# A conditioned transformer block on one core: a rebuilt start, reordered passes, a third MLP buffer, and the high parts of the score operands stacked from GpSimd's queue

## The chip, the core and the metric

The kernel runs on one core of a Trainium2 chip. The core has five engines with queues of their own: TensorE (PE, with its weight loads shown as PEld), VectorE (DVE), ScalarE (ACT), GpSimd (POOL) and SyncE (SP), which here only issues DMAs. They meet at semaphores. The metric is the device time of one launch in microseconds (us), the median over runs.

## What is computed

Eight sequences of 256 tokens with 288 features pass one transformer block whose scales, shifts and gates come from a condition vector per sequence:

```python
mod = swish(c) @ w_mod + b_mod
sh_msa, sc_msa, g_msa, sh_mlp, sc_mlp, g_mlp = split(mod, 6)
xn = ln(x) * (1 + sc_msa) + sh_msa
q, k, v = (xn @ w_qkv + b_qkv)            # 16 heads of 18
q, k = ln(q) * g_q, ln(k) * g_k
o = softmax(q @ k.T * 18 ** -0.5) @ v
x = x + g_msa * (o @ w_proj + b_proj)
xn2 = ln(x) * (1 + sc_mlp) + sh_mlp
x = x + g_mlp * (gelu(xn2 @ w1 + b1) @ w2 + b2)
```

All is float32. Each wide product is made of three rounded ones: high by high, high by low and low by high part, where the high part is a rounded copy written by ScalarE and the low part is the rest, subtracted by VectorE.

## The kernel before

The program is written out by hand, one instruction stream per engine, with no scheduler: the order in each stream and the semaphores are all that sets the order of work. It has a filling part and then a loop `p` over the eight sequences.

**Filling.** SP loads the condition, `x` of the first sequences, `w_mod` in two pieces and the weights. PE multiplies the condition by `w_mod` (`mod_product`, L358): for sequences 0 and 1 in a form broadcast over 128 partitions, which gives their scale and shift rows at once (read by ACT in `first_scale`), and for all sequences as 8 rows (`mod_rows_product`), which ACT reads into `mod_rows`. Once all six kinds are read and `gated_b2` is made, SP writes `mod_rows` to `mod_scratch` in HBM, waits for that, and from then on each sequence's scale, shift and gate rows are loaded from there. DVE centres `w_qkv` over heads' features, ACT and DVE split the weights, and PE makes q, k, v of sequences 0 and 1 (`qkv`).

**The layer norms.** `ln_statistics`, `ln_variance`, then on GpSimd one small power, `ln_power` (L340), that gives 1/sqrt, while DVE does `ln_scale`; `ln_shift` needs both. Then PE transposes (`ln_transpose`, L380 and L382), ACT rounds (`ln_high`), DVE subtracts (`ln_low`). `which` is 0 for the norm before q, k, v and 1 for the one before the MLP.

**Stacking.** After q and k are normalised and transposed (`qk_transpose`, L404), ACT writes their high parts (`qk_high`, semaphore `s_qkh`) and DVE the low parts (`qk_low`, `s_qkl`) into `qk_parts`, in three steps. The score products want high and low parts on top of each other in one tile of 55 rows per head pair, so 18 DMAs, six for each of three blocks of heads, copy them from `qk_parts` to `qkT` (`stack_rows`, L211): two for each of three bands. All 18 are issued by SP, after the last `qk_low`.

**The loop.** In step `p` PE makes scores of head pairs `u` = 0 to 7 (`scores`, L417), ACT takes the exponential of each, PE multiplies by v (`values`, L429), and between them PE makes q, k, v of sequence `p`+2, the q and k transposes of `p`+1, and after the attention's own transposes (`attn_transpose`, L440) the projection of `p` and the MLP of `m` = `p`-1: `up` in five units (L372), gelu on ACT (L702), the low part by DVE (`split_hidden`, L947), `down` (L476). Units 3 and 4 of `down` are made in the next step between scores 1 and 2. `hidden`, `hid_hi` and `hid_lo` have two buffers each. PSUM banks are shared: bank 2 and 3 hold scores of even `u` and the transposes of norm 0, bank 6 and 7 hold scores 1 and the transposes of norm 1. So the first score of a step waits for norm 0's `ln_low`, and the second for norm 1's.

## Time and profile before

| | us |
|---|---|
| median of 3 runs | 365.02 (363.7 to 366.19) |
| the profiled execution | 365.78 |
| its span, first to last instruction | 364.0 |
| PE busy | 308.9 |
| DVE busy | 227.8 |
| ACT busy | 206.5 |
| GpSimd busy | 15.9 |

The profile gives busy time by engine, the clock that TensorE was granted (tenths of full speed), what the DMA engines moved, and the chain of work that ended last. A row of the timeline says when an instruction began, how long it took, its engine and line, what it writes and reads, and in square brackets how long its engine was idle before it and what ended that.

### The profile page before, as it was taken

The page shows a single profiled execution, that of the slowest core. Times are in us where ns is not written, and L with a number is a line of the kernel's source. Part 1 is how long each engine was busy: PE and PEld are TensorE (multiplying, and loading weights), DVE is VectorE, ACT ScalarE, POOL GpSimd, SP SyncE. Part 2 cuts the span into 40 slices and gives each one's busy share as a digit, 9 for nine tenths or more (in the row PEclk, how much of TensorE's full clock was granted, in tenths as well). Part 3 has the DMA queues.
Part 4 walks back from the last instruction along what each step waited for, and adds up shares of the span by engine and source line. Part 5 has one row for each costly group of instructions (what it writes and reads, how often), then busy time and mean ns, then how long its engine had stood idle before and what let it go on. Part 6 is the DMA issues. An engine that isn't in the chain of part 4 may idle for free.

```text
span 364.0 us, 6479 instructions
## 1 busy us (share of the span) xinstructions
PE 308.9 (85%) x2404; PEld 254.4 (70%) x2404; DVE 227.8 (63%) x552; ACT 206.5 (57%) x349; POOL 15.9 (4%) x30
## 2 busy tenths in 40 slices
PE   0948953996299999999999999999999889979995
PEld 0617542665166997699769976997699679759995
DVE  3464856049784877587758775877376768336532
ACT  6061541695358448844884488448844973764331
POOL 4000000000000000000000000000000000000000
PEclk9997995698659999999999999999999999999999
DMA  7980015674440446144603551145014514520010
GB/s 186 241 253 1 2 28 173 167 249 126 131 128 2 108 136 157 36 107 129 165 32 78 137 154 34 43 133 163 32 44 137 156 34 131 163 75 2 1 50 32
DMA packets 21194, 37.82 MB, mean 104 GB/s; under 512 B 3024, under 2 KB 13754, under 8 KB 21160
## 3 DMA queue, kind: packets, MB, share of 16 engines
q1 hardware_dynamic: 21160, 37.37, 37.1%
q8 instruction: 21, 0.34, 0.4%
q14 instruction: 13, 0.11, 0.1%
HBM read 19.01 MB, written 2.42 MB: 59 GB/s over the span
## 4 chain that ended last, share of the span: by engine, by line
PE 73%; DVE 9%; ACT 6%; issue 6%; DMA 4%; SPq 2%; DVEq 0%; ACTq 0%
PE psum L372 29%; PE psum L476 16%; PE psum L429 9%; PE psum L417 6%; PE psum L358 5%; PE psum L404 2%; PE psum L440 2%; PE psum L380 2%; DMA raw_mod<-in_b_mod 2%; ACT prob L686 1%; DMA qkT<-qk_parts 1%; SPq L211 1%; DVE qk_parts L899 1%; PE psum L382 1%; DVE o_lo L921 1%
## 5 line engine op out<-in xcount | busy, mean ns | idle before, releaser
L686 ACT ACTIVATE prob<-psum 128x1024 f32<-128x1024 f32 x64 | 62.6, 1020 | 13.2 <-PE psum L417 12.2
L702 ACT ACTIVATE hidden<-psum 128x512 f32<-128x512 f32 (+1 forms) x40 | 21.7, 543 | 46.8 <-PE psum L372 46.8
L476 PE MATMUL psum<-w_hi,hid_hi 128*128 128x288 f32 x144 | 43.4, 301 | 0.4 <-DVE hid_lo L947 0.3
L907 DVE COPY attn<-psum 128x256 f32<-128x256 f32 x32 | 13.5, 423 | 47.4 <-PE psum L429 47.1
L476 PE MATMUL psum<-w_hi,hid_lo 128*128 128x288 f32 x144 | 42.6, 296 | 0.0
L476 PE MATMUL psum<-w_lo,hid_hi 128*128 128x288 f32 x144 | 42.5, 295 | 0.0
L947 DVE TENSOR_TENSOR hid_lo<-hidden,hid_hi 128x512 fp32r<-128x512 f32 (+1 forms) x40 | 25.4, 636 | 21.5 <-ACT hid_hi L702 20.6
L417 PE MATMUL psum<-qkT 55*128 55x256 f32 x256 | 30.4, 342 | 9.2 <-DVE xs_tail_mlp L857 5.1
L429 PE MATMUL psum<-prob,v_ext 128*32 128x256 f32 x512 | 36.0, 401 | 1.3 <-ACT prob L686 1.2
L417 PEld LDWEIGHTS psum<-qkT 55*128 55x128 f32 x256 | 20.2, 205 | 23.7 <-issue 12.8
L372 PE MATMUL psum<-xs_hi_mlp,w_hi 128*128 128x256 f32 x144 | 30.9, 296 | 0.0
L372 PE MATMUL psum<-xs_lo_mlp,w_hi 128*128 128x256 f32 x144 | 28.9, 282 | 0.0
L372 PE MATMUL psum<-xs_hi_mlp,w_lo 128*128 128x256 f32 x144 | 28.7, 280 | 0.0
L476 PEld LDWEIGHTS psum<-w_hi,hid_hi 128*128 128x128 f32 x144 | 27.2, 189 | 1.6 <-issue 0.5
L372 PE MATMUL psum<-w_hi,xs_hi_qkv 128*128 128x432 f32 x64 | 22.2, 430 | 6.9 <-DVE xs_tail_qkv L857 6.8
L476 PEld LDWEIGHTS psum<-w_lo,hid_hi 128*128 128x128 f32 x144 | 27.2, 189 | 0.0
L476 PEld LDWEIGHTS psum<-w_hi,hid_lo 128*128 128x128 f32 x144 | 27.1, 188 | 0.0
L358 PE MATMUL psum<-raw_mod,silu 96*8 96x288 f32 (+3 forms) x60 | 18.6, 473 | 8.8 <-DMA raw_mod<-in_b_mod 8.8
L429 PEld LDWEIGHTS psum<-prob,v_ext 128*32 128x32 f32 x512 | 13.7, 112 | 14.6 <-issue 5.7
L372 PEld LDWEIGHTS psum<-xs_hi_mlp,w_hi 128*128 128x128 f32 x144 | 22.3, 190 | 0.2
L372 PEld LDWEIGHTS psum<-xs_hi_mlp,w_lo 128*128 128x128 f32 x144 | 22.0, 188 | 0.0
L372 PEld LDWEIGHTS psum<-xs_lo_mlp,w_hi 128*128 128x128 f32 x144 | 22.0, 188 | 0.0
(133 smaller groups left out, 629.3 us busy)
## 6 DMA issues: line engine op xcount, KB each, us to landing
qkT<-qk_parts SPq DMA_DIRECT2D x144, 108.0 KB
x_ln<-in_x SPq DMA_DIRECT2D x8, 288.0 KB, 4.2
gate<-mod_scratch SPq DMA_DIRECT2D x16, 144.0 KB, 3.9
x_res<-in_x SPq DMA_DIRECT2D x8, 288.0 KB, 4.3
scale_rows_mlp<-mod_scratch SPq DMA_DIRECT2D x8, 288.0 KB, 4.5
out<-y SPq DMA_DIRECT2D x8, 288.0 KB, 2.2
scale_rows_qkv<-mod_scratch SPq DMA_DIRECT2D x6, 288.0 KB, 3.6
raw_mod<-in_w_mod SPq DMA_DIRECT2D x1, 1296.0 KB
```

The source lines that it names most:

```text
L358: last = nc.tensor.matmul(dst, lhs(k, rows), raw_mod[0:rows, k, kind * H:(kind + 1) * H], start=(k == 0), stop=(k == 2))
L372: last = nc.tensor.matmul(dst, lhsT, rhs, start=(n == 0), stop=(n == len(terms) - 1))
L380: nc.tensor.transpose(psum[:, two, j * SEQ + t * P:j * SEQ + (t + 1) * P], z[which][:, t, j * P:(j + 1) * P], ident[:, :])
L404: last = nc.tensor.transpose(psum[0:rows, qk_bank(n, i), at * SEQ + t * P:at * SEQ + (t + 1) * P], qk_norm[n % 2][:, t, col:col + rows], i ...
L417: last = nc.tensor.matmul(psum[:, two + j, kt * SEQ:(kt + 1) * SEQ], qkT[rows, u // BLOCKS, 1, u % BLOCKS, kt * P:(kt + 1) * P], qkT[rows, ...
L429: last = nc.tensor.matmul(psum[32 * c:32 * c + 32, 4 + g % 2, 0:SEQ], v_ext[p % 3][:, kt, 4 * g + c, :], prob[:, u % 4, j * 2 * SEQ + kt * ...
L440: last = nc.tensor.transpose(psum[:, t, g * P:(g + 1) * P], attn[:, g, t * P:(t + 1) * P], ident[:, :])
L476: last = nc.tensor.matmul(psum[:, t, 0:H], a[:, i % 2, tok], w[:, f, :], start=(f == 0 and n == 0), stop=(f == FT - 1 and n == 2))
L686: nc.scalar.activation(prob[:, u % 4, :].rearrange("p (c n) -> p c n", c=2), psum[:, score_bank(u):score_bank(u) + 2, :], ACT.Exp).then_in ...
L702: last = nc.scalar.activation(dst[:, i % 2, 0:n], psum[:, 4 + i % 2, 0:n], ACT.Gelu_apprx_tanh)
L907: nc.vector.tensor_copy(attn[:, g, :], psum[:, 4 + g % 2, 0:SEQ]).then_inc(s_attn, 1)
L947: nc.vector.tensor_tensor(hid_lo[:, i % 2, 0:n], hidden[:, i % 2, 0:n], hid_hi[:, i % 2, 0:n], ALU.subtract).then_inc(s_hs, 1)
```

## The change

**Filling.** Only sequence 0's scale rows come from the wide product; those of 1 and 2 are made by a product of one column of `ident` with `mod_rows` (`row_product`), which has 8 rows of depth. `w_mod` is loaded ahead of `x`. The mod products of kinds 2, 3 stand ahead of the first q, k, v, those of kinds 4, 5 behind the last one. DVE centres `w_qkv` by halves, and ACT rounds and DVE splits by halves. `x`'s split parts of sequence 1 have tiles of their own. The stacking of sequence 0 no longer stands behind the store of `mod_rows`, and `w1` is rounded in the filling.

**GpSimd.** The two DMAs of each block that copy only high parts (band 0) are issued from GpSimd's queue for every sequence, as soon as `qk_high` is done; SP issues the other 12. In the queue they stand ahead of a power of the layer norms: ahead of that of sequence 2 in the filling, of that of sequence 3 in step 0, and of norm 1's in each later step.

**The loop.** `ln_transpose(1, 0)` moves from the end of step 0 into step 1. In each step `ln_transpose(0, p + 3)` moves ahead of the projection, the last q and k transposes behind `values(p, 3)`, and `ln_transpose(1, p)` behind `up` 4 and `down` 2. `hidden` and its parts have three buffers, the split `x` of the MLP one in place of two.

```diff
-STACKED = 96
 ROWS = 7
+HBUFS = 3
+STACK_SPLIT = 8
 O_BANK, QK_BANK = 6, 2
...
+        def score_bank(p, u):
+            return 6 if u == 1 and p != 1 else 2 if u % 2 == 0 else 0
 
         def qkv_bank(n, t):
...
-                    stack_rows(sp, s_stk[k], k, 0, Q_HI, K_HI)
+                    if n >= STACK_SPLIT:
+                        stack_rows(sp, s_stk[k], k, 0, Q_HI, K_HI)
 
             def store(m):
...
+            load_mod(slice(0, 2 * H), s_mod1)
             load_x(0)
-            load_mod(slice(0, 2 * H), s_mod1)
...
             load_weights("w1")
+            stack(0)
+            load_x(3)
             sp.wait_ge(s_rows, 6)
             sp.wait_ge(s_gb2, 1)
             sp.dma_start(mod_scratch[:, :, :], mod_rows[:, :, :]).then_inc(s_stored, 16)
+            sp.dma_start(raw_w2[:, :, :], w2.rearrange("(k p) n -> p k n", p=P)).then_inc(s_w2raw, 16)
             sp.wait_ge(s_stored, 16)
-            load_scale(0, 2)
-            load_x(3)
-            stack(0)
-            sp.dma_start(raw_w2[:, :, :], w2.rearrange("(k p) n -> p k n", p=P)).then_inc(s_w2raw, 16)
             load_scale(0, 3)
+            load_scale(1, 0)
+            load_residual(0)
             load_x(4)
...
+                if p == 0:
+                    stack(p + 1)
                 if p + 4 < SEQS:
                     load_scale(0, p + 4)
                 if p + 5 < SEQS:
                     load_x(p + 5)
+                if 0 < p < SEQS - 1:
+                    stack(p + 1)
                 if p + 1 < SEQS:
-                    stack(p + 1)
...
+            def stack_high(n):
+                pool.wait_ge(s_qkh, BLOCKS * n + BLOCKS)
+                for k in range(BLOCKS):
+                    pool.wait_ge(s_score, scored_before(n, k))
+                    stack_rows(pool, s_stkh[k], k, 0, Q_HI, K_HI)
+
             ln_power(0, 0)
             ln_power(0, 1)
+            stack_high(0)
             ln_power(0, 2)
             for p in range(SEQS):
-                if p + 3 < SEQS:
+                if 0 < p < SEQS - 3:
+                    ln_power(0, p + 3)
+                if p + 1 < STACK_SPLIT:
+                    stack_high(p + 1)
+                if p == 0:
                     ln_power(0, p + 3)
                 ln_power(1, p)
...
                          (tail, w_tail[:, cols])]
                 for n, (a, w) in enumerate(terms):
...
+            last.then_inc(s_bcmm, 1)
...
-            pe.wait_ge(s_w["qkv"], 1)
-            pe.wait_ge(s_scale[0], 32)
+            pe.wait_ge(s_rows, 2)
+            pe.wait_ge(s_scale[0], 16)
+            for kind in range(2):
+                last = row_product(psum[:, 4 + kind, 0:H], 1, kind)
+            last.then_inc(s_bcmm, 1)
+            pe.wait_ge(s_mod2, 32)
...
-                qkv(0, 1, half)
+            pe.wait_ge(s_rows, 4)
+            qkv(0, 1, 0)
             ln_transpose(0, 1)
-            pe.wait_ge(s_mod2, 32)
-            for kind in range(2, 4):
-                last = mod_rows_product(kind, 2 + kind)
-            last.then_inc(s_rowmm, 1)
+            qkv(0, 1, 1)
+            pe.wait_ge(s_scale[0], 32)
+            for kind in range(2):
+                last = row_product(psum[:, 4 + kind, 0:H], 2, kind)
+            last.then_inc(s_bcmm, 1)
             pe.wait_ge(s_v, 1)
...
-                last = mod_rows_product(kind, kind)
-            last.then_inc(s_rowmm, 1)
             qk_transpose(0, 0)
...
             for half in range(2):
                 qkv(1, 1, half)
+            pe.wait_ge(s_v, 3)
+            for kind in range(4, 6):
...
-                if p >= 1:
+                if older:
                     pe.wait_ge(s_xs[1], p)
...
+                if p == 1:
+                    pe.wait_ge(s_pg, TILES)
+                    ln_transpose(1, 0)
                 scores(p, 4)
...
+                if p == 1:
+                    scores(p, 5)
+                    values(p, 1)
+                    scores(p, 6)
+                    pe.wait_ge(s_xs[1], 1)
                     qkv(p + 2, 0, 0)
-                scores(p, 5)
...
+                if p == 0:
+                    values(p, 2)
+                    pe.wait_ge(s_exp, UNITS * p + UNITS - 1)
+                    qk_transpose(p + 1, 0)
+                    qk_transpose(p + 1, 1)
...
-                if more:
+                values(p, 3)
+                if more and p >= 1:
                     pe.wait_ge(s_exp, UNITS * p + UNITS - 1)
                     qk_transpose(p + 1, 0)
                     qk_transpose(p + 1, 1)
-                values(p, 3)
...
+                if p + 3 < SEQS:
+                    pe.wait_ge(s_qkl, BLOCKS * (p + 1) + BLOCKS)
+                    ln_transpose(0, p + 3)
                 project(p, 0)
                 project(p, 1)
                 if mlp:
+                    up(m, 2)
                     down(m, 0)
-                    up(m, 2)
+                    up(m, 3)
                     down(m, 1)
-                if p + 3 < SEQS:
-                    pe.wait_ge(s_qkl, BLOCKS * (p + 1) + BLOCKS)
-                    ln_transpose(0, p + 3)
-                if mlp:
-                    up(m, 3)
+                    up(m, 4)
                     down(m, 2)
-                pe.wait_ge(s_pg, TILES * p + 2)
-                ln_transpose(1, p)
-                if mlp:
-                    up(m, 4)
+                    pe.wait_ge(s_pg, TILES * p + 2)
...
+                    last = nc.scalar.activation(dst[:, i % HBUFS, 0:n], psum[:, 4 + i % 2, 0:n], ACT.Gelu_apprx_tanh)
                 last.then_inc(s_gelu, 1)
 
             def round_weights(n):
                 cols = weight_cols[n]
                 act.wait_ge(s_raw[n], 16)
                 for k in range(2):
...
+            first_scale(2)
+            round_weights("w1")
...
+                mod_row(kind, kind + 1)
             ln_high(0, 2)
+            round_tail("w1")
...
+                    ln_high(1, 0)
...
+                if p + 3 < SEQS:
+                    ln_high(0, p + 3)
...
-                    load_table(ACT.Exp)
+                    for i in range(2, MU):
+                        gelu(m, i)
+                    if more:
+                        load_table(ACT.Exp)
+                    ln_high(1, p)
...
-                if chain:
-                    qk_variance(p + 1)
                 if older:
                     gate_y(p - 2)
                 if chain:
+                    qk_variance(p + 1)
...
-                if norm:
+                if p == 0:
+                    qk_low(p + 1, 0)
+                    qk_low(p + 1, 1)
+                    split_main("w1", 1)
+                if norm and p >= 1:
                     ln_scale(0, p + 3)
+                    ln_shift(0, p + 3)
                 attn_read(p, 3)
-                if norm:
-                    ln_shift(0, p + 3)
...
+                if p == 0:
+                    ln_scale(0, p + 3)
                 o_low(p)
                 if p == 0:
-                    split_weights("w1")
+                    ln_shift(0, p + 3)
+                    split_tail("w1").then_inc(s_w["w1"], 1)
...
                 ln_variance(1, p)
+                if norm:
+                    ln_low(0, p + 3)
                 ln_scale(1, p)
                 if mlp:
-                    split_hidden(m, 2)
-                if norm:
-                    ln_low(0, p + 3)
+                    split_hidden(m, 3)
                 ln_shift(1, p)
-                add_gated_b2(p)
-                if mlp:
-                    split_hidden(m, 3)
...
                 if mlp:
                     split_hidden(m, 4)
+                    ln_low(1, p)
+                add_gated_b2(p)
```

GpSimd's queue, filling and step 0, with what each waits for. Before, behind the memsets:

```order
L340 TENSOR_TENSOR ln_rstd_qkv<-ln_var_qkv,minus_half 128x2 [waits ln_variance_qkv,stack_shift_rows_set,constants_made]
L340 TENSOR_TENSOR ln_rstd_qkv<-ln_var_qkv,minus_half 128x2 [waits ln_variance_qkv] x3
L340 TENSOR_TENSOR ln_rstd_mlp<-ln_var_mlp,minus_half 128x2 [waits ln_variance_mlp]
L340 TENSOR_TENSOR ln_rstd_qkv<-ln_var_qkv,minus_half 128x2 [waits ln_variance_qkv]
L340 TENSOR_TENSOR ln_rstd_mlp<-ln_var_mlp,minus_half 128x2 [waits ln_variance_mlp]
```

The same place now, from the power of sequence 1 to that of sequence 3:

```order
L356 TENSOR_TENSOR ln_rstd_qkv<-ln_var_qkv,minus_half 128x2 [waits ln_variance_qkv]
L224 DMA qkT<-qk_parts 18x1536 [waits scores_done,qk_high]
L224 DMA qkT<-qk_parts 18x1536
L224 DMA qkT<-qk_parts 18x1536 [waits scores_done]
L224 DMA qkT<-qk_parts 18x1536
L224 DMA qkT<-qk_parts 18x1536 [waits scores_done]
L224 DMA qkT<-qk_parts 18x1536
L356 TENSOR_TENSOR ln_rstd_qkv<-ln_var_qkv,minus_half 128x2 [waits ln_variance_qkv]
L224 DMA qkT<-qk_parts 18x1536 [waits scores_done,qk_high]
```

Six DMAs now stand between the powers, and behind the last row shown five more and then the power of sequence 3.

PE at the end of step 0, from the projection (`o_hi`) on, before:

```order
L372 MATMUL psum<-w_hi,o_hi 128x288 x2
L372 MATMUL psum<-w_lo,o_hi 128x288 x2
L372 MATMUL psum<-w_hi,o_lo 128x288 x2
L372 MATMUL psum<-w_tail,o_tail 128x288
L380 MATMUL psum<-ident,z_qkv 128x128 x2
L382 MATMUL psum<-ident,z_qkv 32x128
L380 MATMUL psum<-ident,z_qkv 128x128 x2
L382 MATMUL psum<-ident,z_qkv 32x128
L380 MATMUL psum<-ident,z_mlp 128x128 x2
L382 MATMUL psum<-ident,z_mlp 32x128
L380 MATMUL psum<-ident,z_mlp 128x128 x2
L382 MATMUL psum<-ident,z_mlp 32x128
```

And now, from the transposes of the attention's output (`o_norm`) on:

```order
L480 MATMUL psum<-ident,o_norm 128x128 x2
L482 MATMUL psum<-ident,o_norm 32x128
L412 MATMUL psum<-ident,z_qkv 128x128 x2
L414 MATMUL psum<-ident,z_qkv 32x128
L412 MATMUL psum<-ident,z_qkv 128x128 x2
L414 MATMUL psum<-ident,z_qkv 32x128
L404 MATMUL psum<-w_hi,o_hi 128x288 x2
L404 MATMUL psum<-w_lo,o_hi 128x288 x2
L404 MATMUL psum<-w_hi,o_lo 128x288 x2
L404 MATMUL psum<-w_tail,o_tail 128x288
```

The transposes of norm 0 stand ahead of the projection, and those of norm 1 (`z_mlp`) are gone from this step.

PE in step 2, from the third `values` to the attention's transposes, before and now:

```order
L429 MATMUL psum<-prob,v_ext 32x256 x8
L372 MATMUL psum<-w_hi,xs_hi_qkv 128x432 x2
L372 MATMUL psum<-w_lo,xs_hi_qkv 128x432 x2
L372 MATMUL psum<-w_hi,xs_lo_qkv 128x432 x2
L372 MATMUL psum<-w_tail,xs_tail_qkv 128x432
L404 MATMUL psum<-ident,qk_norm 108x128 x8
L429 MATMUL psum<-prob,v_ext 32x256 x8
L440 MATMUL psum<-ident,attn 128x128 x8
```

```order
L463 MATMUL psum<-prob,v_ext 32x256 x8
L404 MATMUL psum<-w_hi,xs_hi_qkv 128x432 x2
L404 MATMUL psum<-w_lo,xs_hi_qkv 128x432 x2
L404 MATMUL psum<-w_hi,xs_lo_qkv 128x432 x2
L404 MATMUL psum<-w_tail,xs_tail_qkv 128x432
L463 MATMUL psum<-prob,v_ext 32x256 x8
L437 MATMUL psum<-ident,qk_norm 108x128 x8
L474 MATMUL psum<-ident,attn 128x128 x8
```

The transposes of q and k now stand between the last `values` and the transposes of `attn`, whose copy DVE makes from that last `values`.

## Rows read from the trace of the kernel before

**Rows 1.** The page: span, then busy time, share and count by engine.
```profile
span 364.0 us, 6479 instructions
PE 308.9 (85%) x2404; PEld 254.4 (70%) x2404; DVE 227.8 (63%) x552; ACT 206.5 (57%) x349; POOL 15.9 (4%) x30
```
**Rows 2.** Windows: stretch, its length, busy time by engine, granted clock, DMA share, GB/s.
```profile
core 0: us, PE busy (x) PEld busy (x) DVE busy (x) ACT busy (x) POOL busy (x), PEclk, DMA share, GB/s
0.00:8.80 8.80, 0.00 (x0) 0.02 (x1) 2.92 (x14) 5.73 (x5) 3.83 (x15) 1.00 0.69 178
...
50.40:63.80 13.40, 2.75 (x15) 1.92 (x14) 8.21 (x21) 3.37 (x8) 0.00 (x0) 0.60 0.49 138
63.80:99.80 36.00, 25.25 (x172) 17.69 (x172) 20.26 (x44) 21.80 (x33) 1.59 (x2) 0.78 0.57 168
...
172.80:209.20 36.40, 34.81 (x295) 29.68 (x295) 26.03 (x66) 24.05 (x42) 1.59 (x2) 1.00 0.38 103
```
**Rows 3.** Timeline: start, length, engine, line, [idle before]. Filling, to the first q product.
```profile
8.81 12.46 PE L358 MATMUL psum<-raw_mod,silu 96*128 96x288 f32 x36 [8.81 <-DMA raw_mod<-in_b_mod]
...
14.95 0.41 ACT L726 ACTIVATE scale_rows_qkv<-psum 128x288 f32<-128x288 f32 x1 [8.27 <-PE psum L358]
...
28.85 1.06 PE L372 MATMUL psum<-w_hi,xs_hi_qkv 128*128 128x432 f32 x2 [6.77 <-DVE xs_tail_qkv L857]
```
**Rows 4.** Timeline, filling: from sequence 0's products to its split q and k.
```profile
36.95 3.08 PE L358 MATMUL psum<-raw_mod,silu 96*8 96x288 f32 x12
...
37.62 1.35 DVE L861 TENSOR_REDUCE qk_sum<-squares 128x64 f32<-128x1152 f32 x1 [5.68 <-ACT squares L656]
...
42.93 1.43 DVE L884 TENSOR_TENSOR qk_norm<-qk_norm,qk_rstd 128x576 f32<-128x576 f32 x2
...
46.08 1.58 PE L404 MATMUL psum<-ident,qk_norm 128*108 128x128 f32 x12
...
48.28 0.36 ACT L680 ACTIVATE qk_parts<-psum 72x256 fp32r<-72x256 f32 x1
...
49.23 0.41 DVE L901 TENSOR_TENSOR qk_parts<-psum,qk_parts 72x256 fp32r<-72x256 f32 x1
```
**Rows 5.** Timeline: stacking of sequence 0, norm 0 of sequence 2, first exponential.
```profile
53.41 9.16 SPq L211 DMA_DIRECT2D qkT<-qk_parts  x11
...
59.37 0.66 PE L380 MATMUL psum<-ident,z_qkv 128*128 128x128 f32 x2 [8.96 <-DVE z_qkv L846]
...
62.48 1.22 PE L417 MATMUL psum<-qkT 55*128 55x256 f32 x8 [1.59 <-DMA qkT<-qk_parts]
63.37 2.94 ACT L686 ACTIVATE prob<-psum 128x1024 f32<-128x1024 f32 x3 [0.97 <-issue]
```
**Rows 6.** GpSimd's powers, and SP's issues in 52 to 70 us (ns: least, median, most).
```profile
45.65 0.69 POOL L340 TENSOR_TENSOR ln_rstd_qkv<-ln_var_qkv,minus_half 128x2 f32<-128x2 f32 x1 [23.37 <-DVE ln_var_qkv L832]
...
238.20 0.90 POOL L340 TENSOR_TENSOR ln_rstd_mlp<-ln_var_mlp,minus_half 128x2 f32<-128x2 f32 x1 [14.30 <-DVE ln_var_mlp L832]
...
L211 SPq DMA_DIRECT2D qkT<-qk_parts x18: 725/782/1101, 53.4 to 67.9; - x18
```
**Rows 7.** Timeline: end of step 0.
```profile
83.65 0.37 ACT L680 ACTIVATE qk_parts<-psum 72x256 fp32r<-72x256 f32 x1
...
92.23 0.82 DVE L821 BATCH_NORM_STATS2 ln_stats_mlp<-x 128x6 f32<-128x288 f32 x2
...
96.55 0.66 PE L380 MATMUL psum<-ident,z_mlp 128*128 128x128 f32 x2 [5.93 <-DVE z_mlp L846]
...
97.99 0.79 PE L417 MATMUL psum<-qkT 55*128 55x256 f32 x4
```
**Rows 8.** Timeline of PE: its three waits in one step of the steady part (step 4).
```profile
227.26 1.09 PE L440 MATMUL psum<-ident,attn 128*128 128x128 f32 x8 [0.55 <-DVE attn L907]
...
233.16 0.54 PE L372 MATMUL psum<-w_hi,o_hi 128*128 128x288 f32 x2 [0.39 <-DVE o_tail L923]
...
246.67 0.50 PE L417 MATMUL psum<-qkT 55*128 55x256 f32 x4 [0.65 <-DVE xs_tail_mlp L857]
```

More of the change, by code:

```diff
@@ L1034, in _ @@
                 qk_normalise(1, t)
-            ln_scale(0, 2)
-            ln_shift(0, 2)
-            ln_low(0, 2)
             dve.wait_ge(s_flag, 1)
```

289 lines of the change are left out of this document (163 added, 126 removed).

## The prediction

> **What bounds the kernel now.** Read the page first: PE is busy 308.9 of 364.0 us, no other engine over 63% [rows 1]. That is a mean over parts with different limits, so read the windows next [rows 2]. In a steady step (172.8 to 209.2) PE is busy 34.81 of 36.40 us at full clock: it is the bound, and only 1.6 us a step is to be had. In the filling it is not: from 50.4 to 63.8 PE works 2.75 of 13.4 us, at a granted clock of 0.60, and in step 0 (63.8 to 99.8) 25.25 of 36.0, at 0.78. Then read the timeline of these stretches. PE's first product waits 8.81 us for `b_mod`, which queues behind `w_mod` and `x`; the first q product comes only at 28.85 [rows 3]. Sequence 0's split q and k are done at 49.64 (49.23 + 0.41) [rows 4], yet the first score product starts at 62.48, on a DMA of the stacking, and PE had sat idle 8.96 us before that for norm 0 of sequence 2, whose scale rows came by way of the store to HBM [rows 5]. Step 0 ends with a wait of 5.93 us for norm 1 [rows 7]. In a steady step PE's waits are three: 0.55 for the copy of `attn`, 0.39 for `o_tail`, 0.65 for norm 1's split [rows 8].
>
> **The filling, step by step.** Let c be what one DMA issue costs GpSimd's queue; I choose it below.
>
> 1. `w_mod` goes ahead of `x`, 288 KB less in front of it: at 178 GB/s [rows 2] 1.7 us. The products start at 7.1.
> 2. Of the 36 products from 8.81 to 21.27 the first 12 end at 14.95, where ACT reads them [rows 3]; the 24 others take 6.3 us, and 12 of them go: -3.1. What replaces them (four narrow products) stands where PE waits for DVE.
> 3. Between these and the first q product lie 7.6 us (21.27 to 28.85) of ACT and DVE. The statistics of sequence 1 leave this stretch (0.82 for the pair [rows 7], about 1.2 with what follows them), and the work by halves overlaps ACT with DVE, an estimated 0.8: -2.0. The first q product comes at 28.85 - 1.7 - 3.1 - 2.0 = 22.05.
> 4. The sum of squares follows it 8.8 us later as before (37.62 less 28.85): 30.85. The 3.08 us of products at 36.95 [rows 4] now lie in PE's wait ahead of the first q product. `ln_low(0, 1)` no longer stands inside the chain from sum to rsqrt (1.1 us, estimate): before it took 5.3 (37.62 to 42.93), now 4.2, so `qk_norm` is done at 30.85 + 4.2 + 1.43 = 36.5.
> 5. Its transposes waited until 46.08 behind the products of kinds 4 and 5; now they follow at once, at 36.6, 9.5 earlier. Last high part: 48.64 - 9.5 = 39.1; last low part: 49.64 - 9.5 = 40.1.
> 6. Here the old chain was broken by the store and SP's 18 issues. Now SP issues four DMAs for block 0 from 40.1 on (0.78 each [rows 6]), so they are out at 43.2 and hidden by what follows. But GpSimd issues its six from 39.1, and only then takes the power of sequence 2 (0.69 [rows 6]): 39.1 + 6c + 0.8. With c = 1.0 that is 45.9, and `ln_shift` (0.95) ends at 46.9. The old path from there to the first exponential took 4.0 (59.37 to 63.37 [rows 5]) with a DMA wait of its own of about 1.0; now ACT rounds the tail of `w1` in it (about 1.2). First exponential: 46.9 + 4.0 = 50.9, against 63.37: **-12.5**.
>
> **Step 0.** Moving norm 1's transposes out ends the wait of 5.93. But the first score of step 1 waits for `ln_low(0, 3)`, and that hangs on the power of sequence 3, behind GpSimd's next six. In the old clock: the last `qk_high` was done at 84.0 [rows 7] and comes about 0.5 earlier, because ACT no longer rounds `w1` there: 83.5 + 6c + 0.8 = 90.3, `ln_shift` 91.2, transposes, projection, residuals, statistics (0.82) and `ln_low` 7.5 more (the old stretch from the projection to the variance at 93.5 was 7.1): 98.8 against 97.99 [rows 7]. **+0.8**. Without GpSimd's queue in the way it would be near 93.5: all that this step could give is eaten there.
>
> **Step 1.** Norm 1 of sequence 0 is in it now (0.66 us of transposes), but under ScalarE's exponentials; q, k, v of sequence 3 wait for its split until about 8.5 us into the step instead of 7, and `values` 1 and a score, formerly behind them, stand ahead: **-1.2**, an estimate with 1 us to either side.
>
> **Steady steps.** The 0.55 goes (with the weight load's part about 0.65), since eight transposes cover the copy. The 0.39 goes, since norm 0's transposes cover `o_tail`. The 0.65 grows: `up` 4, 0.9 us of PE's work, stood between norm 1's transposes and score 0, and now only score 0 stands under the chain of ACT and DVE, which takes 1.9 from transposes to `ln_low`; the wait becomes 1.35. Per step -0.65 - 0.3 + 0.65 = -0.3; in steps 2 to 4 and less in 5 to 7: **-1.2**. The third buffer takes nothing from PE's work and has no wait of its own to remove in these steps; it lets `up` run a unit ahead. At the end it removes one wait of 0.3: **-0.3**. GpSimd's issues must fit here too. They begin at about 231 in step 4, and the power that ran at 238.20 [rows 6] may now run some 3.7 later, since `ln_shift(1, p)` stands behind one more split: room for 10.9 us before anyone waits, so up to c = 1.8 they are free. SP has 12 issues in place of 18, 9.4 us, and nobody waited for it in these steps.
>
> **What c is.** No row shows a DMA issued by GpSimd. From below: SP's shortest issue of this kind, 0.73; from above I take 1.7, SP's longest (1.10 [rows 6]) and half of it more, since a queue that takes 0.69 to 0.90 for a power of two elements is slow at small work. I choose 1.0, between SP's median 0.78 and its longest.
>
> What the rule on such DMAs would make of it stands by itself: the Trainium skill's page "DMA: Bandwidth & Descriptors", section "Latency and other measured facts", puts the first byte of a DMA from GpSimd at about 1 us against 0.6 from SP, since software writes its descriptors. As an estimate from that page an issue is SP's 0.78 and 0.4 more, 1.2, and the result would be 353. No run here shows it yet.
>
> **Sum.** -12.5 + 0.8 - 1.2 - 1.2 - 0.3 = -14.4. Against the profiled execution's own 365.78: 351.4. That execution lies 0.76 above the median of the runs, so the median becomes 350.6. I say 350.5. Each 0.1 of c counts twelve times, 1.2 us.
>
> **Rivals.**
>
> - *GpSimd's issues are cheap* (c near 0.5, as an issue only hands over work): 12 x 0.5 = 6 us less, 344.6. For it: SP spends 0.78 on the same transfer. Against: GpSimd's slowness at its own small work [rows 6].
> - *The norm chain at the step's end costs more.* ACT has the gelu of unit 4 and a table load ahead of `ln_high(1, p)` now, and DVE four splits ahead of `ln_low(1, p)`. I find both just in time, 0.5 us to spare; if they are not, each of six steps loses 1.0: 356.6.
> - *Slower than before: GpSimd's queue becomes the bound.* From c = 1.8 on, each of six steps also waits for norm 1's power. At c = 1.9 this and the twelve issues have eaten the gain (12 x 0.9 = 10.8, and 6 x 0.5 = 3.0); at c = 2.1 it is +13.2 + 10.2, so 374. For it: the power stands behind the DMAs in one queue, a place where a delay reaches PE. The Trainium skill's page "SBUF — State Buffer", section "Who interferes with whom", speaks for it: a DVE instruction in a two-port mode locks GpSimd out while it would write descriptors. Against it: what DVE does in these stretches reads PSUM or has two inputs, save for short scalings of 0.2.
> - *No difference within 1%.* PE falls to half clock in the new waits at 36 and 44 and the filling gives half of what I count, with c at 1.3: 362.
>
> **Chances.** My forecast, c from 0.73 to 1.7 and the rest as above: 0.68. Cheap issues 0.12, the norm chain 0.10, slower 0.05, no difference 0.05. A measurement here can tell about 1%, 361.4 to 368.7, from no change. So faster 0.90, same 0.05, slower 0.05. The range: 345 (c near 0.5) to 359 (c = 1.7, 350.6 + 8.4).
>
> **What would show it.** In the profile after: first product near 7.1, first q product near 22, last `qk_low` of sequence 0 near 40, six issues on GpSimd's queue behind 39 with c between them, PE waiting for `z_qkv` of sequence 2, first exponential near 51, PE idle for several us in step 0 on `z_qkv` of sequence 3, steady steps of 36.1 with the waits at `attn` and `o_tail` gone and one of about 1.35 for `xs_tail_mlp`. I am wrong if that z is not what PE waits for, if steady steps grow, or if the issue time on GpSimd's queue lies outside 0.73 to 1.7.

## The result: 364.4 us against 364.7, and the profile after

| | before | after |
|---|---|---|
| median of the runs, us | 364.71 (20 runs) | 364.38 (20 runs) |
| ratio after / before | | 0.991 (0.989 to 0.994) |
| profiled execution, us (span) | 365.78 (364.0) | 360.35 (358.6) |

The runs of the changed kernel spread from 359.1 to 366.4 with mean granted clocks from 0.943 down to 0.91, those of before from 362.4 to 366.6. The ratio leaves out ten of the changed kernel's twenty runs, those over 1.5% above its fastest, which showed lower granted clocks (0.91 to 0.925). So the change brought 0.9% by the ratio, some 3 us, and 0.1% by the medians of all runs; 350.5 was predicted, and the range ended at 359.

The page of the changed kernel, to be read against [rows 1]:

```profile
span 358.6 us, 6496 instructions
PE 312.6 (87%) x2400; PEld 258.6 (72%) x2400; DVE 228.3 (64%) x553; ACT 208.8 (58%) x350; POOL 39.3 (11%) x78
PEclk9999887966899989998999899989999999999999
```

and the same last line of the kernel before:

```profile
PEclk9997995698659999999999999999999999999999
```

The change removed products, yet PE is busy 3.7 us longer. Work that takes longer without being more is a matter of the clock, and the last lines say where: from the fifteenth slice on there are only nines before, and after an 8 in slices 15, 19, 23 and 27, which is once in a step.

The filling, in the timeline (start, length, engine, line, in brackets the idle time before and what ended it), to be read against [rows 3 to 5]:

```profile
7.00 10.98 PE L385 MATMUL psum<-raw_mod,silu 96*128 96x288 f32 x24 [7.00 <-DMA raw_mod<-in_b_mod]
...
36.88 2.43 PE L437 MATMUL psum<-ident,qk_norm 128*108 128x128 f32 x12 [2.93 <-DVE qk_norm L960]
...
40.39 3.14 POOL L224 DMA_DIRECT2D qkT<-qk_parts  x6 [13.92 <-ACT qk_parts L742]
...
40.96 12.93 SPq L224 DMA_DIRECT2D qkT<-qk_parts  x12
...
43.55 0.73 POOL L356 TENSOR_TENSOR ln_rstd_qkv<-ln_var_qkv,minus_half 128x2 f32<-128x2 f32 x1
...
52.00 1.23 PE L451 MATMUL psum<-qkT 55*128 55x256 f32 x8 [5.42 <-DMA qkT<-qk_parts]
...
52.84 2.94 ACT L748 ACTIVATE prob<-psum 128x1024 f32<-128x1024 f32 x3 [3.70 <-PE psum L451]
```

Up to the split of q and k the steps came within 1.1 us of the prediction: products from 7.00 (7.1), transposes at 36.88 (36.6). GpSimd spent 0.52 us per issue, half of the c that was chosen, and its power ended at 44.28, where 45.9 was forecast. But the first score did not wait for that power. PE waited 5.42 us for the stacked rows themselves, which landed 11.0 us after SP's first issue.

Step 0, against [rows 7]:

```profile
72.10 2.99 POOL L224 DMA_DIRECT2D qkT<-qk_parts  x6 [27.82 <-ACT qk_parts L742]
...
75.11 0.73 POOL L356 TENSOR_TENSOR ln_rstd_qkv<-ln_var_qkv,minus_half 128x2 f32<-128x2 f32 x1
...
77.03 0.66 PE L412 MATMUL psum<-ident,z_qkv 128*128 128x128 f32 x2 [4.83 <-DVE z_qkv L923]
...
85.65 1.22 PE L451 MATMUL psum<-qkT 55*128 55x256 f32 x8 [3.77 <-DVE xs_tail_qkv L933]
```

PE waits 4.83 us for `z_qkv` and 3.77 for its split; step 1's first score starts at 85.65, against 97.99.

The steady part. The first read of transposed attention by DVE (`o_recip`) marks the same point in each step; before:

```profile
119.46 0.25 DVE L913 RECIPROCAL o_recip<-psum 128x16 f32<-128x16 f32 x1
...
155.84 0.25 DVE L913 RECIPROCAL o_recip<-psum 128x16 f32<-128x16 f32 x1
...
295.20 0.25 DVE L913 RECIPROCAL o_recip<-psum 128x16 f32<-128x16 f32 x1
```

and after:

```profile
107.10 0.25 DVE L989 RECIPROCAL o_recip<-psum 128x16 f32<-128x16 f32 x1
...
144.59 0.25 DVE L989 RECIPROCAL o_recip<-psum 128x16 f32<-128x16 f32 x1
...
290.08 0.25 DVE L989 RECIPROCAL o_recip<-psum 128x16 f32<-128x16 f32 x1
```

At 107.10 the changed kernel leads by 12.36 us, five steps later by 5.12. Between lie 175.74 us before and 182.98 after: 7.24 us lost, where 1.2 were to be gained. A step takes 37.49 in place of 36.4. PE's timeline shows where, here in step 3:

```profile
162.99 0.50 PE L451 MATMUL psum<-qkT 55*128 55x256 f32 x4 [1.49 <-DVE xs_tail_mlp L933]
163.42 0.46 PE L510 MATMUL psum<-w_hi,hid_hi 128*128 128x288 f32 x1
163.67 0.44 PE L510 MATMUL psum<-w_lo,hid_hi 128*128 128x288 f32 x1
163.91 0.44 PE L510 MATMUL psum<-w_hi,hid_lo 128*128 128x288 f32 x1
...
167.18 0.29 PE L510 MATMUL psum<-w_lo,hid_hi 128*128 128x288 f32 x1
```

The wait for norm 1's split is 1.49 us, close to what was foreseen (1.35). What was not foreseen stands behind it: the `down` products start every 0.24 us and not every 0.133, until PE is at full clock again 3.6 us later. The windows of 4 us right behind that wait, one for each step (the clock is the third figure from the end), for the changed kernel

```profile
125.90:129.90 4.00, 4.00 (x20) 3.95 (x18) 0.32 (x1) 1.02 (x1) 0.00 (x0) 0.57 0.62 210
163.40:167.40 4.00, 4.00 (x20) 3.95 (x18) 0.32 (x1) 1.02 (x1) 0.00 (x0) 0.57 0.78 230
...
275.90:279.90 4.00, 4.00 (x20) 3.91 (x18) 0.28 (x1) 1.02 (x1) 0.00 (x0) 0.57 0.66 193
308.90:312.90 4.00, 4.00 (x40) 3.13 (x38) 1.13 (x3) 1.90 (x2) 0.00 (x0) 1.00 0.69 209
```

and for the kernel before, whose wait there is 0.65:

```profile
137.90:141.90 4.00, 4.00 (x40) 3.14 (x38) 2.55 (x8) 3.80 (x5) 0.00 (x0) 1.00 0.66 173
```

Twenty products in 4 us against forty. It happens behind five of the six waits, not behind the last.

Where the time went, each row the difference after less before up to that point, and what the prediction had for the stretch:

| stretch, up to | before, us | after, us | stretch's share | predicted |
|---|---|---|---|---|
| first exponential | 63.37 | 52.84 | -10.5 | -12.5 |
| first score of step 1 | 97.99 | 85.65 | -1.8 | +0.8 |
| `o_recip` of step 1 | 119.46 | 107.10 | 0.0 | -1.2 |
| `o_recip` of step 6 | 295.20 | 290.08 | +7.2 | -1.2 |
| end of the span | 364.0 | 358.6 | -0.3 | -0.3 |

### The profile page after: what moved, and what is told of

Its sections match the earlier page's. It is cut to its first block, busy times and chain, and to the rows that moved or that the text cites. A ratio compares the mean times of both kernels' runs of the same rounds, so it can differ in the third digit from the quotient of the medians.

```text
span 358.6 us, 6496 instructions
## 1 busy us (share of the span) xinstructions
PE 312.6 (87%) x2400; PEld 258.6 (72%) x2400; DVE 228.3 (64%) x553; ACT 208.8 (58%) x350; POOL 39.3 (11%) x78
## 4 chain that ended last, share of the span: by engine, by line
PE 76%; DVE 7%; ACT 5%; issue 5%; DMA 3%; SPq 1%; POOL 1%; DVEq 0%; ACTq 0%
PE psum L404 31%; PE psum L510 18%; PE psum L463 9%; PE psum L451 6%; PE psum L437 4%; PE psum L385 3%; PE psum L412 2%; PE psum L474 2%; ACT prob L748 2%; DMA qkT<-qk_parts 2%; DMA raw_mod<-in_b_mod 1%; SPq L224 1%; PE psum L414 1%; POOL qkT L224 1%; ACT xs_tail_mlp L708 1%
## 5 line engine op out<-in xcount | busy, mean ns | idle before, releaser
L748 ACT ACTIVATE prob<-psum 128x1024 f32<-128x1024 f32 x64 | 63.1, 1020 | 36.4 <-PE psum L451 35.6
L510 PE MATMUL psum<-w_hi,hid_hi 128*128 128x288 f32 x144 | 46.8, 325 | 0.0
L451 PEld LDWEIGHTS psum<-qkT 55*128 55x128 f32 x256 | 20.0, 203 | 36.6 <-issue 16.3
L510 PE MATMUL psum<-w_hi,hid_lo 128*128 128x288 f32 x144 | 46.1, 320 | 0.0
L510 PE MATMUL psum<-w_lo,hid_hi 128*128 128x288 f32 x144 | 45.9, 319 | 0.0
L224 POOL DMA_DIRECT2D qkT<-qk_parts x48 | 24.1, 510 | 123.8 <-ACT qk_parts L742 123.8
L510 PEld LDWEIGHTS psum<-w_hi,hid_hi 128*128 128x128 f32 x144 | 30.7, 213 | 0.8
L510 PEld LDWEIGHTS psum<-w_lo,hid_hi 128*128 128x128 f32 x144 | 30.6, 212 | 0.0
L510 PEld LDWEIGHTS psum<-w_hi,hid_lo 128*128 128x128 f32 x144 | 30.5, 212 | 0.0
L404 PE MATMUL psum<-xs_hi_mlp,w_hi 128*128 128x256 f32 x144 | 30.0, 290 | 0.0
L385 PE MATMUL psum<-raw_mod,silu 96*8 96x288 f32 (+3 forms) x48 | 17.1, 525 | 7.0 <-DMA raw_mod<-in_b_mod 7.0
L1031 DVE TENSOR_TENSOR y<-psum,gate 128x288 f32<-128x288 f32 x16 | 6.6, 452 | 24.8 <-PE psum L510 24.8
```

The costliest lines, as they stand in the source:

```text
L224: engine.dma_start(qkT[at:at + HD, k, :, :, :].bitcast(F32).rearrange("p c b n -> p c (b n)"), src.bitcast(F32).rearrange("p a b n -> p a ...
L385: last = nc.tensor.matmul(dst, lhs(k, rows), raw_mod[0:rows, k, kind * H:(kind + 1) * H], start=(k == 0), stop=(k == 2))
L404: last = nc.tensor.matmul(dst, lhsT, rhs, start=(n == 0), stop=(n == len(terms) - 1))
L451: last = nc.tensor.matmul(psum[:, two + j, kt * SEQ:(kt + 1) * SEQ], qkT[rows, u // BLOCKS, 1, u % BLOCKS, kt * P:(kt + 1) * P], qkT[rows, ...
L510: last = nc.tensor.matmul(psum[:, t, 0:H], a[:, i % HBUFS, tok], w[:, f, :], start=(f == 0 and n == 0), stop=(f == FT - 1 and n == 2))
L748: nc.scalar.activation(prob[:, u % 4, :].rearrange("p (c n) -> p c n", c=2), psum[:, score_bank(p, u):score_bank(p, u) + 2, :], ACT.Exp).t ...
```

## The experiments

Each ratio is to the kernel before, run beside it on the same chip. "Step" is the time from one `o_recip` to the next in the steady part; "stacking" the time from SP's first issue for sequence 0 to the first score, given where that score waited for the stacked rows. Both are read from one profiled execution of each kernel. Three dots in a difference mark lines left out.

| run | median, us | ratio (95%) | step | stacking |
|---|---|---|---|---|
| changed kernel, again | 362.23 | 0.990 (0.985 to 0.995) | 37.5 | 11.1 |
| `down` 3 in the wait | 347.15 | 0.953 (0.949 to 0.957) | 34.6 | 11.3 |
| filler in the wait | 354.90 | 0.972 (0.969 to 0.976) | 35.95 | 11.3 |
| `up` 4 behind the transposes | 365.26 | 1.000 (0.996 to 1.003) | 37.2 to 39.4 | 11.3 |
| two buffers | 374.99 | 1.018 (1.014 to 1.022) | 37.4 to 40.1 | 12.4 |
| before with `down` 3 in its wait | 364.70 | 1.000 (0.997 to 1.002) | 36.4 | 9.0 |
| SP stacks all | 357.53 | 0.980 (0.976 to 0.983) | 37.5 | 8.1 |
| SP stacks all, `down` 3 in the wait | 342.57 | 0.937 (0.934 to 0.941) | 34.6 | 7.8 |
| power ahead of GpSimd's issues | 360.62 | 0.987 (0.982 to 0.991) | 37.5 | 11.6 |
| GpSimd stacks block 0 only, `down` 3 in the wait | 343.83 | 0.939 (0.935 to 0.943) | 34.6 | 7.2 |
| norm 0 early, SP, `down` 3 in the wait | 343.57 | 0.935 (0.931 to 0.940) | 34.6 | 7.8 |
| before with GpSimd's six issues | 364.96 | 1.001 (0.999 to 1.003) | 36.4 | |

### The wait in the steady steps

**`down` 3 in the wait.** The same work, one call moved:

```diff
                 scores(p, 0)
                 if older:
+                    down(p - 2, MU - 2)
                     pe.wait_ge(s_xs[1], p)
                 scores(p, 1)
                 if older:
-                    down(p - 2, MU - 2)
                     down(p - 2, MU - 1)
```

> down(p-2, 3) moves between the first score product and the wait for norm 1's split, so the same work fills the wait. In the changed kernel each of steps 2 to 7 (period 37.49 us) has there an idle of 1.49 us and then 15 of the next 18 down products at half clock (a pitch of 0.24 us against 0.133, 1.6 us lost). Theory A (the grown wait is what lost the gain, and half the price is the clock that falls in it): both go, a step takes 34.4, six steps give 18.6 us, 341.8 against a span-plus of 360.35. Theory B (the clock falls for another reason than this wait): only the idle goes, 36.0 a step, 351.4. Theory C (ScalarE's exponentials or the split set the pace and the wait only moves): within 2 us of 360.

A step takes 34.60:

```profile
142.01 0.25 DVE L989 RECIPROCAL o_recip<-psum 128x16 f32<-128x16 f32 x1
...
176.60 0.25 DVE L989 RECIPROCAL o_recip<-psum 128x16 f32<-128x16 f32 x1
```

and PE has no idle time and full clock, here in a stretch a little longer than a step:

```profile
167.50:205.00 37.50, 37.50 (x324) 31.48 (x323) 28.34 (x70) 26.87 (x46) 4.39 (x8) 1.00 0.35 98
```

Theory A holds. It is 2.9 us a step, of which 1.49 is the wait. The span of the profiled execution is 15.6 us shorter (343.0 against 358.6) where I had 18.6: 2.89 in each of five steps and 1.1 elsewhere.

**Filler in the wait.** Eleven products of 128x256 whose result nobody reads, and nothing moved. It tells the clock from the idle time, since only the clock can pay for added work.

```diff
                 scores(p, 0)
                 if older:
+                    pe.wait_ge(s_gelu, MU * (p - 2) + 4)
+                    for _ in range(11):
+                        nc.tensor.matmul(psum[:, 5, 0:SEQ], w_hi[:, 0, 0:P], w_hi[:, 0, 0:SEQ], start=True, stop=True)
                     pe.wait_ge(s_xs[1], p)
```

> Eleven products of 128x256 that nobody reads (into a PSUM bank that is free there) are added in steps 2 to 7 between the first score product and the wait for norm 1's split: 11 x 0.12 = 1.3 us of PE work in an idle of 1.49. No useful work is moved, so only the clock can answer. Theory A (PE's clock falls because it idles there): the down products behind the wait take 0.133 each again, a step 35.9 in place of 37.49, 350.8. Theory B (it falls for another reason): 37.5 a step, 360.

```profile
163.80 0.51 PE L451 MATMUL psum<-qkT 55*128 55x256 f32 x4
164.24 0.40 PE L510 MATMUL psum<-w_hi,hid_hi 128*128 128x288 f32 x1
164.48 0.29 PE L510 MATMUL psum<-w_lo,hid_hi 128*128 128x288 f32 x1
```

More work, and 1.9% faster than the changed kernel as it stands (the ratios to before are 0.972 and 0.991). The step is 35.95, 1.35 above the 34.60 of the run before, which is the filler. So the 2.89 us that a step loses divide into 1.54 for the clock (37.49 less 35.95) and 1.35 for idle time. Fifteen products at 0.24 in place of 0.133 us apart, counted in the timeline of step 3, give 1.6 for the clock. Useless products cost less there than they bring, and useful ones gain twice.

**`up` 4 behind the transposes.** The order in which the wait was 0.65, on PE, ACT and DVE. Memory holds the second buffer of norm 1's split that it wants only with two hidden buffers.

```diff
-                    up(m, 4)
                     down(m, 2)
                     pe.wait_ge(s_pg, TILES * p + 2)
                     ln_transpose(1, p)
+                    up(m, 4)
...
```

> The tail of a step in the order of the kernel before: the fifth unit of the up products stands behind norm 1's transposes again (ScalarE and VectorE follow suit, with a second buffer for norm 1's split and two for the hidden units, since the memory holds no more); all else is as changed. Theory A: the wait behind the first score is 0.65 as it was, PE keeps full clock behind it, a step takes 37.49 - 0.84 - 1.6 = 35.1 to 36.1, 348 to 353 in all. Theory B (something else of the new order costs the steady steps their 1.1 us): 37.5 a step, 360.

```profile
238.72 0.41 PE L412 MATMUL psum<-ident,z_mlp 128*128 128x128 f32 x2 [1.89 <-DVE z_mlp L924]
...
241.48 0.50 PE L451 MATMUL psum<-qkT 55*128 55x256 f32 x4 [0.67 <-DVE xs_tail_mlp L934]
```

The wait behind the score went back to 0.67 as expected, and the time did not follow: 37.2 a step and 39.4 for the first one, not 35.1 to 36.1. A wait of 1.89 for `z_mlp` opened ahead of the transposes. The window of a whole step shows PE at full clock, busy as long as in the run with `down` 3 in the wait (34.6):

```profile
147.50:184.65 37.15, 34.61 (x295) 29.50 (x294) 26.10 (x67) 24.04 (x41) 4.40 (x8) 1.00 0.39 106
```

So this step loses its 2.6 us to idle time alone, 1.89 and 0.67, and nothing to the clock, and so do the two behind it. The step before it has the same 1.89 (at 124.91), but there PE ran at half clock from about 126 to 132.5, and it took 39.4. So the same wait in the same place brings the clock down in one step and not in three, and waits longer than the changed kernel's 1.49 can leave it up: the length of a wait doesn't decide it alone. VectorE waits 2.93 us here for a hidden unit of ScalarE (at 233.20), ahead of the statistics of norm 1, and the next run, with two buffers in the changed order, has the same wait: the two buffers have a part in the 1.89. How large it is, no run shows.

**Two buffers.** `HBUFS = 2`, all orders as changed.

> The changed kernel with two buffers for the hidden units in place of three: the third buffer alone undone, all orders as changed. Theory A (as predicted, the third buffer is worth 0.3 at the end and nothing in the steady steps, since two gelus and splits are always ahead): same steps of 37.5 and 360 to 364 in all. Theory B (the new order of the tail, up 2 before down 0, needs it): waits of PE for hid_lo or gelu of about 0.5 to 1.5 a step, 365 to 370.

Both theories miss. It is 10 us slower than the changed kernel, though no wait for `hid_lo` appears on PE. The queue that waits is ACT's: gelu 2 can't start before `down` 0 has read its buffer, so VectorE's split 2 is late, and behind it stand the statistics of norm 1.

```profile
121.04 0.60 ACT L764 ACTIVATE hidden<-psum 128x512 f32<-128x512 f32 x1 [3.00 <-PE psum L510]
...
122.16 0.69 DVE L1023 TENSOR_TENSOR hid_lo<-hidden,hid_hi 128x512 fp32r<-128x512 f32 x1 [2.93 <-ACT hid_hi L764]
...
122.77 0.81 DVE L898 BATCH_NORM_STATS2 ln_stats_mlp<-x 128x6 f32<-128x288 f32 x2
...
127.67 0.41 PE L412 MATMUL psum<-ident,z_mlp 128*128 128x128 f32 x2 [1.05 <-DVE z_mlp L923]
...
130.68 0.80 PE L451 MATMUL psum<-qkT 55*128 55x256 f32 x4 [1.73 <-DVE xs_tail_mlp L933]
```

The steps are 37.4 to 40.1. In the 5 us behind the second wait, 1.73 in each of four steps, the granted clock was 0.50, 0.69, 1.00 and 0.50, and the step of 37.4 is the one where it stayed up. The order of the changed tail needs its third buffer. With two, the old place of `up` 4 is the better one (365 against 375), so the run before did get something from it; against three buffers it wasn't tried, for lack of memory.

**Before with `down` 3 in its wait.** The same move in the kernel before.

> The kernel before with one move: down(p-2, 3) stands between the first score product and the wait for norm 1's split, as in the fastest kernels. Theory A (the fill takes only what that wait costs in each order): 0.65 a step goes, nothing else, since PE kept full clock behind a wait of 0.65: six steps, 3.9 us, 360.7. If it were 344 to 350, the changed order would be worth nothing in the steady steps. Theory B (the wait moves to the next unit): 364.

Theory B. The 0.65 is gone, and a wait for the exponentials, one call further on, has taken its place; the step is 36.36.

```profile
139.48 1.07 PE L429 MATMUL psum<-prob,v_ext 128*32 128x256 f32 x16 [0.41 <-ACT prob L687]
```

In the old order the move is worth nothing, in the new one 3.8% (0.991 to 0.953). The new order is what makes a step of 34.60 possible; it only left its gain in one wait and what the clock made of it.

### The stacking

**SP stacks all.** GpSimd's part alone undone, in the changed kernel:

```diff
-STACK_SPLIT = 8
+STACK_SPLIT = 0
...
```

> GpSimd's part is undone: SP issues all 18 stacking DMAs of every sequence, in the order block 0, 1, 2; all else is as changed. Theory A (the stacking is limited by its transfers, 144 GB/s from 40 to 54 us, whoever issues them; GpSimd's four for blocks 1 and 2 compete with block 0): the first score comes as long after SP's first issue as before, 9.1 us, so near 50.0 and not 52.0, the power of sequence 3 in step 0 no longer stands behind six issues (3.0 us), and steady steps stay at 37.5; 4 to 5 us faster, 356. Theory B (GpSimd's issues do relieve SP, as the prediction had it): the first score comes 1.5 to 5 us later than 52.0, and the time is 362 to 365 less up to 3 for step 0.

```profile
43.80 10.79 SPq L224 DMA_DIRECT2D qkT<-qk_parts  x13
...
51.89 0.74 PE L452 MATMUL psum<-qkT 55*128 55x256 f32 x8 [2.83 <-DMA qkT<-qk_parts]
```

1.2% faster than the changed kernel, by the ratios to before (0.980 and 0.991; 0.990 when that was run again). Block 0 lands 8.1 us after SP's first issue, though SP now issues six DMAs for it and not four, against 11.0 with GpSimd's help. That is theory A's mechanism, and its time within 1.5 us, but not its first score near 50.0: that came at 51.89, against 52.00 in the changed kernel, because SP's first issue itself came 2.84 us later (43.80 against 40.96). So the profiled executions differ by 1.3 us only (359.01 and 360.35), most of it in step 0, and the rest of the 1.2% lies in executions without a profile. Step 0 is about 1.0 shorter (32.6 from the first score to step 1's, against 33.65), since the power no longer stands behind issues.

**Both.** The fill and SP's stacking together.

> The two edits of the runs before this together: down(p-2, 3) fills the wait, and SP issues all 18 stacking DMAs. Theory A (they act in different places: the steady steps, and the filling with step 0): their gains add, 347.15 less the 4 to 7 us by which SP alone stood under the changed kernel, 341 to 343; no wait in steps 2 to 5 over 0.4 us. Theory B (with PE no longer waiting, SP's 15.3 us of stacking issues a step come on the path, or the two gains were the same one): 346 to 348.

342.57, the gains add. In steps 2 to 5 the longest wait of PE is 0.37, for `o_tail`; 15 us of issues in a step on SP's queue hurt nobody.

**GpSimd stacks block 0 only.** With the fill, two DMAs of the 18 on GpSimd:

```diff
                     stack_rows(sp, s_stk[k], k, 1, Q_LO, K_HI)
-                    if n >= STACK_SPLIT:
+                    if k > 0:
                         stack_rows(sp, s_stk[k], k, 0, Q_HI, K_HI)
...
```

> With down(p-2, 3) in the wait, GpSimd issues only the two high-part DMAs of block 0 in every sequence, SP the 16 others (SP: four for block 0, then six and six). The first score came 11.0 us after SP's first issue with GpSimd's six, 7.8 with SP alone. Theory A (GpSimd's four for blocks 1 and 2 took the transfers from block 0): 7 to 8 us after SP's first issue, the power stands behind 1.0 us of issues in place of 3.1, and the time is that of SP alone with the same fill, 342 to 344. Theory B (what GpSimd issues itself moves later or slower): 9.5 to 11 us after SP's first issue, 345 to 347.

```profile
44.87 1.19 POOL L224 DMA_DIRECT2D qkT<-qk_parts  x2 [20.39 <-ACT qk_parts L742]
...
45.44 14.12 SPq L224 DMA_DIRECT2D qkT<-qk_parts  x16
...
52.67 0.74 PE L451 MATMUL psum<-qkT 55*128 55x256 f32 x8 [0.81 <-DMA qkT<-qk_parts]
```

7.2 us from SP's first issue, the shortest of all, and 7.8 from GpSimd's own, which is what SP alone took. So it isn't the queue that is slow: it is what was put on it. GpSimd's issues for blocks 1 and 2, which nobody waits for yet, moved 432 KB of rows between block 0's own. The Trainium skill states the rule on its page "Trainium Kernel Development and Optimization", section "Key Constraints": the DMAs of all the queues run on the same 16 engines, and issuing from several "only saves the sequencer's issue time". This case agrees: with GpSimd's six in flight SP's own twelve took 1.08 us each (12.93 / 12), against 0.83 for the first 13 with SP alone (10.79 / 13), and block 0 landed later.

**Power ahead of GpSimd's issues.** Each power of norm 0 taken before the six DMAs in the queue, filling and step 0.

```diff
             ln_power(0, 1)
-            stack_high(0)
             ln_power(0, 2)
+            stack_high(0)
...
```

> The changed kernel with the power of sequence 2 ahead of GpSimd's first six issues and the power of sequence 3 ahead of the next six; who issues what stays. The prediction's theory (both powers stand on the path behind 6 issues each, c = 0.52 measured): 2 x 3.1 = 6 us less, 354. Rival (the first score waits for the transfers of the stacking, not for the power; in step 0 VectorE's own order keeps z of sequence 3 until 1.0 us sooner than now): 0 to 1.5 us less, 359 to 363.

The first score comes no earlier, 11.6 us after SP's first issue. In step 0 the wait for `z_qkv` fell from 4.83 to 3.46, and step 1 then waited for stacked rows:

```profile
77.31 0.41 PE L410 MATMUL psum<-ident,z_qkv 128*128 128x128 f32 x2 [3.46 <-DVE z_qkv L921]
...
85.70 1.23 PE L449 MATMUL psum<-qkT 55*128 55x256 f32 x8 [4.22 <-DMA qkT<-qk_parts]
```

The rival's 0 to 1.5 us stand in the profile (358.3 against 358.6), and the prediction's theory, each issue on the path twice over, falls. In step 0 the issues did hold back z, by 1.37 us, but the stacked rows came next.

**Norm 0 early.** In step 0 VectorE scales and shifts `z` of sequence 3 ahead of the last attention read and takes its low part right behind `o_low`; the splits of `w1` go behind.

```diff
                     qk_low(p + 1, 1)
-                    split_main("w1", 1)
-                if norm and p >= 1:
+                if norm:
                     ln_scale(0, p + 3)
                     ln_shift(0, p + 3)
...
```

> The fastest so far (wait filled, SP stacks all) with step 0 changed on VectorE alone: z of sequence 3 is scaled and shifted ahead of the last read of attention, its low part is taken right behind o_low, and the two splits of w1 that stood there go behind. There PE waited 3.46 us for z and then 3.90 for the low part of norm 0. Theory A (VectorE's order sets the end of step 0): both waits go; what is late next is the landing of block 0 of sequence 1's stacking, 7.8 us after SP's first issue, so step 1 starts 2.5 to 3.3 us earlier, 339 to 340. Theory B (the stacking of sequence 1, 11 us from SP's issue in this stretch, is just as late): under 0.5 us, 342.5.

Both waits are gone (0.50 us is left ahead of the transposes of z, for the last low part of q and k) and step 1's first score comes 30.4 us after the first one of step 0 instead of 32.5, waiting now for stacked rows. But that gain is given back inside step 1: from the first score of step 0 to step 1's `o_recip` it takes 54.6 us, against 53.9 without the edit. In this execution PE was granted 0.54 from 90 to 98 us, in the one without the edit 1.00; whether the edit did that, one execution can't show. 343.57 against 342.57, and ratios that overlap: inconclusive, no gain.

**Before with GpSimd's six issues.** That part of the change alone.

> The kernel before with one part of the change alone: GpSimd issues the six DMAs of the high parts (block 0, 1, 2) of every sequence, SP the 12 others. Theory A (the transfers are the limit and GpSimd's four for blocks 1 and 2 compete with block 0): the first score after SP's first issue comes 1 to 3 us later than the 9.07 of before, nothing is gained elsewhere; 365 to 368. Theory B (six issues less in SP's queue bring the first score forward): 360 to 362.

No difference, 1.001. Here z of sequence 2 sets the first score, the copies hide behind it, and the issues of GpSimd (from 49.6) even end before SP begins (56.2). Neither theory's price appears: what GpSimd's six cost depends on whether stacked rows are waited for.

**The changed kernel again.** Unaltered.

> The changed kernel itself once more, unaltered, as the yardstick beside the experiments, and for a second profiled execution: its runs so far lie between 359.1 and 366.4 us, with mean granted clocks from 0.943 down to 0.91. Theory A (the spread is PE's clock: in the filling, where a wait for the second part of w_mod is there in some executions and not in others, and behind the 1.49 us wait of each step): the profiled execution shows the same waits, and where it is slower than 358.6 us it is so in stretches at half clock, the filling or the down products behind the wait. Theory B (another wait comes and goes, on GpSimd's queue or a transfer): a wait of over 1 us that the first profile lacks, in steps 2 to 7.

The same steps of 37.5 and the same waits. Its span is 360.1, and the 1.5 us lie at the start: PE was granted 0.87 in the first 54 us and 0.71 up to 94, where the first profile has 0.94 and 0.78.

```profile
0.00:54.00 54.00, 38.14 (x150) 25.14 (x150) 35.84 (x95) 29.21 (x53) 8.60 (x23) 0.87 0.53 146
54.00:94.00 40.00, 29.20 (x202) 20.44 (x202) 24.59 (x58) 20.91 (x29) 4.41 (x8) 0.71 0.61 178
```

That supports theory A for the filling. What makes the runs at a mean clock of 0.91 wasn't seen, as no profile caught one.

## Why the prediction was wrong, by its steps

- **Filling, steps 1 to 5: right within 1.1 us.** First product 7.00 (7.1), first q product 23.12 (22.05), transposes 36.88 (36.6), last high part 40.09 (39.1), last low part 40.93 (40.1). The first q product was 1.1 late and the stretch behind it 0.8 shorter than the 14.55 counted, so part of the agreement at 36.88 is two errors that cancel.
- **Filling, step 6: the step that failed there.** SP's four DMAs for block 0 were said to be "out at 43.2 and hidden by what follows". The fourth was out at 46.8 only, as the third took 2.27 us and the fourth 1.62 with GpSimd's six in flight (with SP alone the first four took 3.5 in all), and the rows came later still: PE waited 5.42 us for them. The path ran through the transfers, 11.0 us from issue to score, not through GpSimd's queue and the power. Result 52.84 in place of 50.9, so the term was -10.5 and not -12.5.
- **c: outside its bounds.** 0.52, under the 0.73 of SP's shortest issue (a median of 0.50 over all 48). That was the rival of cheap issues, and its 6 us did not come: the six issues in the filling were not on the path, and those in step 0 held z back by 1.37 us only (4.83 less 3.46), part of which other waits took up. A duration can be missed by half at no cost where the chain does not run through it.
- **Step 0: sign wrong.** -1.8 for +0.8; the difference of 2.6 is about that of six issues at 0.50 in place of 1.0.
- **Step 1: -1.2 predicted, 0.0 measured.** No run takes this stretch apart, so its cause stays open.
- **Steady steps: the step that failed in the sum, 8.4 us of the 9.0 by which the profiled execution (360.35) lies above the sum (351.4).** The wait was named and nearly sized, 1.35 against 1.49, but priced as idle time alone. Behind it PE ran at half clock for 3.6 us, 1.54 us more a step; the filler run shows this alone. The rival with a norm chain at the step's end put 1.0 on each step for ACT's and DVE's queues, and got near the size for another reason; the rival with half clock looked at the filling only. The reading of [rows 2], that only 1.6 us a step is to be had, was nearly right as a bound for the gain (34.60 against 36.40 with the wait filled); what it left out is how much a grown wait can lose.
- **Third buffer: mis-sized.** It "has no wait of its own to remove in these steps", and 0.3 at the end. Without it the changed kernel is 10 us slower. It was judged by the old order, where no wait for it stood; the new order (`up` 2 ahead of `down` 0) is what needs it.
- **The slower rival**, GpSimd's queue as the bound, had its condition at c = 1.8 and was far off. The lock on GpSimd that the Trainium skill's page "SBUF — State Buffer", section "Who interferes with whom", tells of did not show here: of 48 issues the longest took 0.69 us. Nor did the 1.2 an issue hold that was worked out as an estimate from the Trainium skill's page "DMA: Bandwidth & Descriptors", section "Latency and other measured facts"; 0.50 was measured.

What stays open: why the clock stayed up behind the sixth wait of 1.48 us and behind three of the four waits of 1.89 with `up` 4 behind the transposes; what happens in the executions of the changed kernel that took 364 to 366 us, 4 to 6 more than the profiled one; why the four kernels with two or no issues on GpSimd had their transposes at 39.4 to 41.0 and the others with the new filling at 36.7 to 37.7. In the former PE waited 1.24 to 2.18 us for the second part of `w_mod`, and the mod products of kinds 2 and 3 behind that wait ran at half clock (5.85 to 5.93 us). Of the seven others five had no such wait (3.08 us), and two had one of 1.10 and 1.44 (4.77 us). All this lies ahead of any instruction that differs, so it may be chance or not; since it works against the four, it doesn't carry their gain, but it hides part of it.

## What to carry to other kernels

Price a wait on TensorE by the idle time and by what the engine does in the microseconds behind it: here 1.49 us of waiting cost 2.89, while 1.89 and 0.67 us in another order cost 2.6. Look for independent work that can stand in the wait, since where the clock falls it is paid twice; which wait to fill depends on the order around it, as the same move was worth 3.8% in one order and nothing in the other. A second queue for DMAs relieves the issuing, not the transfers: put on it only what is waited for first. And judge a buffer by the order that will use it.

## What was unexpected of the hardware

A wait of 1.49 us amid work with no other idle time brought PE down from 2.4 to 1.2 GHz for 3.6 us, in five of six steps and in both profiles of the changed kernel (3.3 us in step 3 of the second), and 0.65 us in the kernel before never did. Nor is the length the whole of it: of four waits of 1.89 us, with `up` 4 behind the transposes, three left the clock at full. Adding products that nobody reads made the kernel 1.9% faster. And a DMA issued by GpSimd occupied its queue for 0.50 us, less than the 0.79 that the same transfer took on SP's.
